# Cross-attention context rows packed as 128 full rows, a 64-row half per batch, and 9 rows standing three times

### What is the reference?

```python
def _L0_xattn_ref(x, h, ws_w, ..., qa_q, qa_wk, qa_wv, mn_w, hn_w):
    # x: context (32, 1601, 256), h: latents (32, 64, 256); STRIDE 8, windows of 16 rows
    seq = jnp.pad(x, ((0, 0), (0, conv_seqlen - seqlen), (0, 0)))
    windows = seq[:, idx, :]                                  # 200 windows of a batch
    summary = windows.reshape(bsz, nwin, dim * SUMMARY_LEN)
    summary = jnp.einsum('bnf,mf->bnm', summary, ws_w)
    ...
    qk = jnp.einsum('bnm,hm->bnh', summary, qa_wk)
    qv = jnp.einsum('bnm,hm->bnh', summary, qa_wv)
    q_scores = jax.nn.softmax(jnp.einsum('qh,bnh->bqn', qa_q, qk) * scale, axis=-1)
    memory = jnp.einsum('bqn,bnh->bqh', q_scores, qv)
    h = h + _rmsnorm2d(memory, mn_w)
    return _rmsnorm2d(h, hn_w)

x = x + _L0_xattn_ref(ctx_1024, _layernorm(x), ...)   # the change acts here
x = x + _L0_attn_ref(_layernorm(x), ...)
x = x + _L0_ffn_ref(_layernorm(x), ...)
```

### What does the change do?

The 201 blocks of a batch are laid out as 128 + 64 + 9. The first 128 fill all rows. The next 64 of the two batches share one tile, batch 0 in rows 0 to 63 and batch 1 in rows 64 to 127. The last 9 stand three times in the opposite row half, 27 rows there: with the weights' high part, high part and low part against the context's high part, low part and high part, so that one product does the three. Half and rest products of the two batches alternate row halves and banks. GpSimd splits the 9 rows' low part, and issues its clearing transfers between (in three of a pair's four chunks, from the second pair on, 40 in all as before). VectorE makes the weights' new layout. The order in the chunks of ScalarE, VectorE and TensorE changes. The core of the diff:

```diff
-NREST = 96
-NBLK = NROW + NREST
+NBLK = 2 * NROW
+FULL = 128
+HALF_ROWS = 64
+REST = NWIN + 1 - FULL - HALF_ROWS
+COPIES = 3
...
-        n_raw = [sb(f"n_raw{i}", [NROW, 2, 2, CF]) for i in range(2)]
-        n_hi = [sb(f"n_hi{i}", [NROW, 2, CF], F32R) for i in range(2)]
-        n_lo = [sb(f"n_lo{i}", [NROW, 2, CF], F32R) for i in range(2)]
-        attention_weights.place_staged_bias(n_raw[0][:, :, :, :].rearrange("p k b f -> p (k b f)"))
+        n_raw = [sb(f"n_raw{i}", [P, 4, CF]) for i in range(2)]
+        n_hi = [sb(f"n_hi{i}", [P, 2, CF], F32R) for i in range(2)]
+        n_lo = [sb(f"n_lo{i}", [P, 2 - i, CF], F32R) for i in range(2)]
...
+        pt_hi = sb("pt_hi", [P, 4, P], F32R)
+        pt_lo = sb("pt_lo", [P, 4, P], F32R)
+        pt_rest = sb("pt_rest", [P, P], F32R)
+        pt_part = sb("pt_part", [P, P])
+        pick = sb("pick", [P, 4])
+        prob_x = sb("prob_x", [P, 2, P])
...
-                for rows, kt in ((NROW, 0), (NREST, 1)):
-                    sp.dma_start(n_raw[c % 2][0:rows, kt],
-                                 io["ctxN"][bass.ds(2 * t, 2), kt * NROW:kt * NROW + rows, c * CF:(c + 1) * CF]
-                                 .rearrange("b p f -> p b f")).then_inc(n_landed[c % 2], 16)
+                sp.dma_start(n_raw[c % 2][:, 0:3, :], io["ctxN"][bass.ds(t, 1), c].rearrange("o p k f -> p (o k) f"))\
+                  .then_inc(n_landed[c % 2], 16)
+                for b in range(2):
+                    o = (1 - b) * HALF_ROWS
+                    sp.dma_start(n_raw[c % 2][o:o + COPIES * REST, 3, :],
+                                 io["ctxC"][bass.ds(t, 1), c, b].rearrange("o p f -> (o p) f"))\
+                      .then_inc(n_landed[c % 2], 16)
+
+            def free_n(t, c):
+                sp.wait_ge(n_lo_done, 2 * CH * t + 2 * (c - 1))
+                sp.wait_ge(rest_lo_done, 2 * CH * t + 2 * (c - 1))
...
+            def rest_low(t, c):
+                pool.wait_ge(n_hi_done, 2 * CH * t + (2 * c + 2))
+                for b in range(2):
+                    r = slice(b * HALF_ROWS, b * HALF_ROWS + REST)
+                    pool.tensor_tensor(n_hi[1][r, 1, :], n_raw[c % 2][r, 3, :], n_hi[1][r, 1, :].bitcast(F32),
+                                       ALU.subtract).then_inc(rest_lo_done, 1)
+
+            def pair(t, clears):
+                for c in range(CH):
+                    rest_low(t, c)
+                    if c < clears:
+                        routing.clear(pool, lent, CLEARED * t + (c - CLEARED))
...
             def split_n(t, c, b):
                 if b == 0:
-                    act.wait_ge(n_landed[c % 2], 32 * (2 * t + (c // 2 + 1)))
+                    act.wait_ge(n_landed[c % 2], 48 * (2 * t + (c // 2 + 1)))
                 if not (isinstance(t, int) and t == 0 and c == 0):
-                    act.wait_ge(pw_done, 2 * CH * t + (2 * c + b - 1))
-                act.activation(n_hi[b][:, :, :], n_raw[c % 2][:, :, b, :], ACT.Copy).then_inc(n_hi_done, 1)
+                    if b == 0:
+                        act.wait_ge(parts_done, 3 * (CH * t + c) - 2)
+                    else:
+                        act.wait_ge(pw_done, 2 * CH * t + 2 * c)
+                act.activation(n_hi[b][:, :, :], n_raw[c % 2][:, 2 * b:2 * b + 2, :], ACT.Copy).then_inc(n_hi_done, 1)
...
                 first = isinstance(t, int) and t == 0
                 for c in range(CH):
-                    if c:
-                        copy_w(t, c - 1, 1)
-                    elif not first:
-                        copy_w(t - 1, CH - 1, 1)
-                    split_n(t, c, 1)
-                    if last and c:
-                        prepare(2 * c - 2)
-                        prepare(2 * c - 1)
+                    if not (first and c == 0):
+                        for b in range(2):
+                            copy_w(*((t, c - 1) if c else (t - 1, CH - 1)), b)
                     if c == CH - 1 and not first:
                         norms.act_e(act, t - 1)
                     if c == CH - 1 and not last:
...
                             split_t(t + 1, c + 1)
                     elif ahead:
                         split_t(t + 2, 0)
+                    if c < CH - 1:
+                        split_n(t, c + 1, 0)
+                    elif not last:
+                        split_n(t + 1, 0, 0)
+                        exponent(t + 1)
                     if c == 2 and not first:
                         norms.act_c(act, t - 1)
-                    copy_pw(t, c, 0)
+                    for b in range(2):
+                        copy_pw(t, c, b)
                     if c < CH - 1:
-                        split_n(t, c + 1, 0)
-                        copy_pw(t, c, 1)
-                        copy_w(t, c, 0)
-                    else:
-                        if not last:
-                            exponent(t + 1)
-                        copy_pw(t, c, 1)
-                        copy_w(t, c, 0)
-                        if not last:
-                            split_n(t + 1, 0, 0)
-                            copy_pt(t + 1)
+                        split_n(t, c + 1, 1)
+                    elif not last:
+                        split_n(t + 1, 0, 1)
+                        copy_pt(t + 1)
...
+                dve.tensor_tensor(n_lo[b][:, :, :], n_raw[c % 2][:, 2 * b:2 + b, :],
+                                  n_hi[b][:, 0:2 - b, :].bitcast(F32), ALU.subtract).then_inc(n_lo_done, 1)
...
+            def copy_rest(t):
+                dve.wait_ge(exp_done, t + 1)
+                if not (isinstance(t, int) and t == 0):
+                    dve.wait_ge(pt_ready, t)
+                for b in range(2):
+                    r = slice(b * HALF_ROWS, (b + 1) * HALF_ROWS)
+                    half, other_half = b * HALF_ROWS, (1 - b) * HALF_ROWS
+                    for h in range(2):
+                        at = 1 - h + FULL
+                        dve.tensor_copy(prob_x[r, h, half:half + HALF_ROWS], prob[r, at:at + HALF_ROWS])\
+                           .then_inc(prob_copied, 1)
+                        rest = prob[r, at + HALF_ROWS:2 - h + NWIN].rearrange("p (o r) -> p o r", o=1)
+                        dve.tensor_copy(prob_x[r, h, other_half:other_half + COPIES * REST]
+                                        .rearrange("p (o r) -> p o r", o=COPIES),
+                                        rest.to_broadcast([HALF_ROWS, COPIES, REST])).then_inc(prob_copied, 1)
...
+                dve.wait_ge(pt_lo_done, t + 1)
+                for b in range(2):
+                    r = slice((1 - b) * HALF_ROWS, (2 - b) * HALF_ROWS)
+                    dve.tensor_scalar(pt_part[r, :], pt_lo[r, 2 + b, :].bitcast(F32), pick[r, 2:3], None, ALU.mult)\
+                       .then_inc(pt_mixed, 1)
+                for b in range(2):
+                    r = slice((1 - b) * HALF_ROWS, (2 - b) * HALF_ROWS)
+                    dve.wait_ge(pt_mixed, 4 * t + (b + 1))
+                    dve.scalar_tensor_tensor(pt_rest[r, :], pt_hi[r, 2 + b, :].bitcast(F32), pick[r, 3:4],
+                                             pt_part[r, :], ALU.mult, ALU.add).then_inc(pt_mixed, 1)
...
+            halves_of = [slice(b * HALF_ROWS, (b + 1) * HALF_ROWS) for b in range(2)]
+
+            def full_blocks(t, c):
+                if c == 0:
                     pe.wait_ge(pt_lo_done, t + 1)
-                pe.wait_ge(n_lo_done, 2 * CH * t + (2 * c + b + 1))
+                pe.wait_ge(n_lo_done, 2 * CH * t + (2 * c + 1))
                 if not (isinstance(t, int) and t == 0 and c == 0):
-                    pe.wait_ge(pw_copied, 2 * CH * t + (2 * c + b - 1))
-                i = 0
-                for kt in range(2):
-                    for x, y in hi_lo_products(pt_hi, pt_lo, n_hi[b], n_lo[b]):
-                        mm = pe.matmul(ps_w[b][:, :], x[:, kt, b, :, :], y[:, kt, :], start=i == 0, stop=i == 5)
-                        i += 1
-                mm.then_inc(pw_done, 1)
+                    pe.wait_ge(pw_copied, 2 * CH * t + 2 * c)
+                for b in range(2):
+                    for i, (x, y) in enumerate(hi_lo_products(pt_hi, pt_lo, n_hi[0], n_lo[0])):
+                        mm = pe.matmul(ps_w[b][:, :], x[:, b, :], y[:, b, :], start=i == 0, stop=False)
+                mm.then_inc(parts_done, 1)
+
+            def half_blocks(t, c):
+                pe.wait_ge(n_lo_done, 2 * CH * t + (2 * c + 2))
+                for i, (x, y) in enumerate(hi_lo_products(pt_hi, pt_lo, n_hi[1], n_lo[1])):
+                    for b, r in enumerate(halves_of):
+                        mm = pe.matmul(ps_w[b][:, :], x[r, 2 + b, :], y[r, 0, :], start=False, stop=False)
+                        if i == 2:
+                            mm.then_inc(parts_done, 1)
+
+            def rest_blocks(t, c):
+                pe.wait_ge(rest_lo_done, 2 * CH * t + (2 * c + 2))
+                pe.wait_ge(parts_done, 3 * (CH * t + c) + 3)
+                if c == 0:
```

(154 more changed lines are left out.)

16 lines of the change are left out of this document (6 added, 10 removed).

### What did one profiled run look like?

How to read it: one execution, slowest core, us unless ns; L and a number is a source line. 1 busy time by engine, 2 the same in 40 slices (tenths; PEclk the granted TensorE clock), 3 DMA queues, 4 the chain that set the end, 5 groups by cost and what they waited for, 6 DMA issues and landing times. The chain is left out here.

```text
span 1260.6 us, 24405 instructions
## 1 busy us (share of the span) xinstructions
PE 1181.2 (94%) x7917; PEld 1065.2 (85%) x7917; DVE 921.7 (73%) x1652; ACT 832.0 (66%) x1465; POOL 377.4 (30%) x413
## 2 busy tenths in 40 slices
PE   7999999999999999999878999974999999999995
PEld 6989999999999999999766877863889889889885
DVE  1477787877777777777656777763888888888883
ACT  2377778787788787877645445532577777777764
POOL 2000000000000000000011455455176676676675
PEclk9999999999999999999999999976999999999998
DMA  4497999899989876565310111113565566566563
GB/s 172 159 296 227 247 245 249 242 258 237 255 239 251 238 222 190 183 196 176 82 51 1 35 50 46 42 55 113 176 161 154 141 171 161 142 165 171 145 151 36
DMA packets 103989, 205.77 MB, mean 163 GB/s; under 512 B 18665, under 2 KB 45553, under 8 KB 103922
## 3 DMA queue, kind: packets, MB, share of 16 engines
q1 hardware_dynamic: 81010, 166.78, 42.5%
q0 software_dynamic: 22912, 38.17, 15.7%
HBM read 164.93 MB, written 42.12 MB: 164 GB/s over the span
## 5 line engine op out<-in xcount | busy, mean ns | idle before, releaser
L493 DVE TENSOR_TENSOR n_lo<-n_raw,n_hi 112x1024 fp32r<-112x1024 f32 x128 | 156.3, 1221 | 15.0 <-ACT n_hi L368 14.7
L631 PE MATMUL ps_m<-v_hi,w_hi 128*128 128x256 f32 x512 | 150.2, 293 | 4.5 <-DVE w_lo L498 4.5
L498 DVE TENSOR_TENSOR w_lo<-ps_v,w_hi 128x512 fp32r<-128x512 f32 x128 | 87.8, 686 | 89.1 <-ACT w_hi L380 89.1
L1474 POOL DMA_DIRECT2D r_xs<-a_bias_row x40 | 24.5, 612 | 412.2 <-PE ps_s L598 412.2
L631 PE MATMUL ps_m<-v_hi,w_lo 128*128 128x256 f32 x512 | 144.8, 283 | 0.0
L631 PE MATMUL ps_m<-v_lo,w_hi 128*128 128x256 f32 x512 | 144.8, 283 | 0.0
L598 PE MATMUL ps_s<-halves,g_hi 128*128 128x404 f32 x512 | 141.5, 357 | 0.2 <-DVE halves L488 0.2
L1815 POOL DMA_INDIRECT out<-e_y,e_token x64 | 112.7, 1761 | 83.8 <-ACT e_y L1869 66.3
L368 ACT ACTIVATE n_hi<-n_raw 112x1024 fp32r<-112x1024 f32 x128 | 135.0, 1055 | 1.1 <-DMA n_raw<-ctxN 1.1
L488 DVE TENSOR_TENSOR halves<-stage,halves 128x1616 fp32r<-128x1616 f32 x64 | 117.8, 1841 | 14.8 <-ACT halves L361 14.8
L1890 ACT ACTIVATE stage<-e_ps_u,e_gub 128x512 f32<-128x512 f32 (+1 forms) x96 | 59.3, 618 | 103.2 <-PE e_ps_u L2031 58.6
(11 more groups left out here) (282 smaller groups left out, 3360.2 us busy)
## 6 DMA issues: line engine op xcount, KB each, us to landing
stage<-ctxT SPq DMA_DIRECT2D x64, 808.0 KB, 6.6
n_raw<-ctxN SPq DMA_DIRECT2D x64, 448.0 KB, 5.7
n_raw<-ctxN SPq DMA_DIRECT2D x64, 384.0 KB, 6.8
e_gu_raw<-gu SPq DMA_DIRECT2D x48, 512.0 KB, 5.0
r_xs<-a_bias_row POOLq DMA_DIRECT2D x40, 514.0 KB, 4.6
e_dn_raw<-dn SPq DMA_DIRECT2D x24, 512.0 KB, 4.4
e_x_raw<-r_xs SPq DMA_DIRECT2D x16, 514.0 KB, 5.0
rows<-ws_w SPq DMA_DIRECT2D x4, 1024.0 KB, 6.6
```

The source lines that it names most:

```text
L493: dve.tensor_tensor(n_lo[b][:, :, :], n_raw[c % 2][:, :, b, :], n_hi[b][:, :, :].bitcast(F32), ALU.subtract).then_inc(n_lo_done, 1)
L498: dve.tensor_tensor(w_lo[c % 2][:, :, :, b, :].rearrange("p h k q -> p k h q"), ps_v[b][:, :].rearrange("p (k h q) -> p k h q", k=CT, h=2) ...
L631: mm = pe.matmul(ps_m[:, 0:D], x[:, h, k, :, :], y[:, ft, :], start=c == 0 and h == 0 and k == 0 and i == 0, stop=c == CH - 1 and h == 1 a ...
```

### What were the times without the change?

| what | value |
|---|---|
| median of 3 runs | 1265.27 us (1262.96 to 1267.38) |
| the profiled execution's own time | 1262.29 us |
| its span | 1260.6 us |
| mean granted TensorE clock | 0.978 of full speed |
| busy in the span: TensorE, its weight loads, VectorE, ScalarE, GpSimd | 94%, 85%, 73%, 66%, 30% |

### What happened to the run time?

| | before | after |
|---|---|---|
| median | 1266.33 us (1262.96 to 1267.61, 4 runs) | 1336.14 us (1334.16 to 1339.87, 4 runs) |
| span of the profiled execution | 1260.6 us | 1335.2 us |
| mean granted TensorE clock | 0.978 | 0.971 |
| busy: TensorE, its weight loads, VectorE, ScalarE, GpSimd | 94%, 85%, 73%, 66%, 30% | 91%, 78%, 73%, 62%, 43% |

A forecast was written before the change was run, and what follows sets the result against it. The prediction took TensorE's issue slots to bound the kernel: 1265 - 29 (two slots saved per chunk) + 10 (waits for bank copies) + 2 (imperfect pairing) = 1248 us, range 1233 to 1274.

The forecast's parts named there:

- TensorE alone sets the pace: In 300 to 340 us TensorE is busy all 40.00 us, VectorE 31.39, ScalarE 32.71; only what TensorE issues counts.
- Twelve slots become ten: In each of 64 chunks, neighbouring half products stream together, 8 cost 4 slots: two slots less, 0.46 us, 29 us in all.
- imperfect pairing: Neighbouring half and rest products on TensorE: 2 us added to the time for pairing that is not perfect.
- GpSimd's small subtractions have a chunk to hide in: GpSimd's small subtractions in each chunk have a chunk to hide in and were given nothing in the sum.
- VectorE's lateness costs nothing: VectorE does less splitting after the change; the forecast gave this nothing and had no term for VectorE being late.
- A wait of 0.6 to 0.8 us for the bank copies: Last chunk of a pair: bank copy about 5.8 us after the scores, TensorE there at 5.2; 15 waits give back 10 us.
- halves that do not overlap: Strongest way to slower: a chunk has 14 slots instead of 12, with the wait 1304 us; chance of slower 0.18.

### Why was the prediction wrong?

The forecast was 1248 us (1233 to 1274), faster; measured were 1336 us, 5.6% slower. The main cause, 51 of the 70 us, is the low-part subtraction of the nine rest rows on GpSimd, which makes VectorE late: with that subtraction cut to 8 of 512 columns the kernel took 1284.8 us. The other 19 us are the changes between 128-row and 64-row products, 48 us, less the 29 us of the two saved slots.

- **TensorE alone sets the pace, so only what it must issue counts.** True of the kernel before, where no product of TensorE waited for another engine in 80 to 600 us, and carried over to the one after with the bank copies of the last chunk as the only wait. There TensorE's products waited 19.8 us for `w_lo`, the low part that VectorE makes of the turned result, and 12.1 us for `pw`, ScalarE's copies of the product banks.
- **Twelve slots become ten, since neighbouring 64-row products stream together: 29 us gained.** The pairing is right: two such products take 0.24 us, one full product 0.23. What the sum left out is the change between 128-row and 64-row products, four times in a chunk: the weight load is then not ahead of the running product, and each change costs about 0.19 us. That is 0.73 to 0.78 us in a chunk, 48 us in 64, against 29 gained. With 128-row products in all ten slots (and the small GpSimd subtraction) the first two chunks of a pair fell by 0.78 and 0.76 us. The 2 us that the sum gave to imperfect pairing were this term, mis-sized by more than twenty times. The Trainium skill says in TensorEngine Tiling (Array Packing), Key Properties, that changing the tiling mode drains TensorE. The trace agrees in that no weight load runs ahead across a change, which costs 0.19 us each time; the draining itself is not seen in it.
- **GpSimd's small subtractions have a chunk to hide in, so they cost nothing.** This step failed, and it cost most. They do finish in time: no product waits for them. But they are 1.55 us each for nine rows, and while one runs some of VectorE's operations between SBUF tiles do not get on: three norm operations of 0.41 to 0.50 us took 1.32 to 1.40 us, and two small ones on the new weights' layout 0.83 in place of 0.28 us on average. The Trainium skill's SBUF — State Buffer, in its section on two separate sides, describes a port pair that GpSimd and a VectorE operation with two SBUF inputs hold against each other for a whole instruction. The trace agrees: two stretched norm operations end 0.29 us after the GpSimd subtractions during which they began. The same kind of subtraction put into the kernel before stretched such an operation from 478 to 893 ns, and cost 8 us.
- **VectorE's lateness costs nothing.** Implied by giving it no term. In the new order ScalarE waits for VectorE's norm statistics before it can begin the softmax of the fourth chunk (3.16 us), the copies of the banks stand behind that, and TensorE's turn waits 1.01 us for them; `w_lo` adds 0.5 to 0.6 us in three chunks. With the subtraction moved to VectorE the norms were short again, yet VectorE carried 1.39 us more at the same place and the kernel took 1323.1 us. So it is the lateness, not GpSimd as such, that the new order has no room for.
- **A wait of 0.6 to 0.8 us for the bank copies in the fourth chunk.** The mechanism is right: with GpSimd's work small and no 64-row product it measured 0.94 us. Its size came out near by some luck: ScalarE's terms (0.71, 1.55, 1.06, 1.75 and 0.58 us) add up to 5.65 us and not to the 5.8 of the forecast, and the 0.49 us by which ScalarE began them behind the scores, after a wait for the norm statistics, is not in it. With the 64-row products TensorE is slow enough to hide most of it. In the kernel with 128-row products only, putting the split behind the copies took the wait away there and made one of the same size in the next chunk; it stayed at 1260.5 us.
- **A slower kernel was to come from halves that do not overlap, 1304 us.** They overlap, and the kernel was slower still, for other reasons.

The sum with the measured sizes: -29 for two slots and +48 for the changes of row form make +19, and the kernel with the small GpSimd subtraction measured 18 us above the kernel before. The +51 of the rest rows' subtraction is itself a difference of two runs; together they are the 70 us. In that sum the forecast's +10 for the bank copies does not appear, as it is hidden while the 64-row products are there.

### What carries over to other kernels?

Before counting slots saved by row-packed products, count how often the kernel changes between packed and full products: here a change cost most of a slot of 512 columns. A packed pair saves 0.22 us against two full slots (0.24 in place of 0.46) and a run of pairs costs two changes, 0.38 us, so by these numbers a run pays from its second pair on (an estimate; no run varies the length), and the single pair of rest rows lost. Before giving "idle" work to GpSimd, look at which VectorE operations run then and what hangs behind them; a free engine is no free place when it stops another. And when an order is rewritten to feed a faster engine, walk the chain of the other engines again through the tightest chunk: about 2.3 us a pair of VectorE held up cost 8 us in the old order, about 3.8 us a pair cost 51 us in the new one.

### What did the runs show of the hardware?

- Two 64-row products of 512 columns on opposite row halves and different banks took 0.24 us together; a change between 64-row and 128-row products added about 0.19 us, shown both by adding pairs and by taking them away.
- GpSimd's subtraction took 1549 ns for 9x512 and 444 ns for 9x8 on average; VectorE's of the same 9x512 took 677 ns, about as long as its 128x512 (692 ns), so on VectorE nine rows were no cheaper than 128.
- The holding up goes both ways. Of GpSimd's two subtractions in a chunk, the first begins while VectorE subtracts 128x512 between SBUF tiles, and took 1.77 to 1.80 us in the rows around 300 to 350 us; the second took 1.28 to 1.36 us.
- A VectorE tensor-scalar with a single tile read was held up as much (414 to 1321 ns) as the operations with two; its subtractions from a PSUM bank were not (678 ns with GpSimd's full work, 679 ns with the small one).
